# Cross-attention and feed-forward layer: third key part one place up on VectorE, shift rows one score half later, later query projections in other banks

## The chip, the cores and the metric

One core of a Trainium2 chip. The metric is the device time of one execution in microseconds (us); of several executions the median is given. A core has five engines that run their own instruction streams and wait for each other by counting semaphores: TensorE (PE; its weight loads are listed as PEld), VectorE (DVE), ScalarE (ACT), GpSimd (POOL) and SyncE (SP, which issues most DMAs). Matmul results land in PSUM, eight banks of 512 float32 values on each of 128 partitions.

## The reference, cut to what matters

```python
x = x + xattn(ctx, ctx, layernorm(x))   # x (32, 56, 128), ctx (32, 1500, 128), 16 heads of 8
#   k = ctx @ Wk + bk ; v = ctx @ Wv + bv ; q = layernorm(x) @ Wq + bq
#   softmax(q k^T / sqrt(8)) v, then @ Wo + bo
x = x + ffn(layernorm(x))               # expert 1 of 16: relu(x @ W1 + b1) @ W2 + b2
```

All is float32. The gate always picks expert 1, so one expert is computed.

## The kernel before, in words

The kernel works in steps, one for each of the 32 batches and two ahead of them. A step numbered b (from -2 to 31) has three batches in hand at once: it computes scores, exponentials and the weighted sum of values for batch b; the row maxima that the softmax of batch b+1 will subtract, and the values of b+1; and the transposed context and the keys of batch b+2. The end of batch b-1 (its sums, their inverses) is done in step b too. Each engine's order of work in a step is written out by hand, in three slots, and each wait is a semaphore.

**TensorE.** A step has 24 score halves, numbered here s0 to s23, eight to a slot: each multiplies 125 keys with half of the heads (`score`, L498) into one of two PSUM banks. Half s(n) waits until ScalarE has taken the exponential of half n-2, which I call e(n-2). Between the halves stand 24 matmuls for the maxima, m0 to m23 (`score_max`, L467), each into one of three banks, so that m(n) waits for VectorE's reduction r(n-3); the transposes of the context (L428); the keys of batch b+2 in three parts (L443 to L446, here parts 0, 1 and 2); the values in three parts (L455); and the products of probabilities and values (L513). In the last slot, ahead of the third half, `turn_sums` (L522) transposes the sums of batch b-1 into bank 7. It waits for all three low key parts of the step, since key part 2 lies in bank 7 too. Ahead of s22 (the seventh half of the last slot) `shift_rows` (L474) transposes the finished maxima, for use as extra rows of the next batch's query operand. Behind s23 come `spread_inverse` (L530) and the third value part (L455); then the next step begins with its s0.

**VectorE.** The 24 reductions r0 to r23 (L851) make up most of its step: nine in the first slot, ten in the second (r9 to r18), five in the last (r19 to r23). Placed among them by the table `K_LO_AT` are three `store_k_lo` (L869), which subtract the high part of the keys from the sum in PSUM and thereby free the key bank. Part 2 stands at (LAST, 0), between r18 and r19. After r23, `split_shift` (L857 to L863) makes the shift; then VectorE waits for `shift_rowed`, copies three of the four blocks of shift rows into the query operand (L891) and finishes the attention of batch b-1 (L843, L846).

**ScalarE** takes e0 to e23 (L668) and copies context, high key parts and values out of PSUM (L683, L691, L677). Its copy of the fourth block of shift rows (L715) stands between e21 and e22. The next step's s0 waits for all four blocks (`shift_stored`) and for e22, its s1 for e23.

**GpSimd** splits the context into a high and a low part for the next keys (L317, L320), copies the query operand (L332) and issues the small query DMAs (L356); SyncE issues the key DMAs (L260).

**Start-up.** The first step (b = -2) runs on all engines only for batch 0's keys and the first quarter of the queries (`queries(0, 1)`). Then comes `rest` on each engine: TensorE, ScalarE and VectorE project the three other quarters (`queries(1, NQ)`: transposes L381, copies L657, projections L385, high parts L660, low parts L813, each quarter in a bank of its own, 1, 2 and 3), and TensorE and VectorE make two bias rows, spread over all partitions (L393, L395, L396, L821, L823), in bank 4. After that TensorE waits for the bias rows, all low query parts and the split key weights, and step -1 begins with m0, m1 and m2 in banks 2, 3 and 4.

Of the kernel before, what the change touches and what calls it, by code (L numbers as in the profile page):

```python
# [42 lines left out]
def xattn_ffn_kernel(nc, x, ctx, Wk, bk, Wv, bv, Wq, bq, Wo, bo, W1, b1, W2, b2, out):  # L43
    B, SQ, D = x.shape
# [41 lines left out]
                 (1, 1, 1, 1, 1, 0, 0, 0, 0, 0, 0, 0))  # L86
    MX_FIRST = [sum(sum(c) for c in MX_COUNTS[:s]) for s in range(SLOTS + 1)]
    assert MX_FIRST[-1] == MX
    K_LO_AT = {(1, 2): 0, (1, 7): 1, (LAST, 0): 2}
    O_AT = {0: 0, 1: 1, 2: 2}  # L90
    PARTS = ((0, 2), (2, UN))
    CTX_PARTS = ((0, 112), (112, KP))
# [2 lines left out]
    with ExitStack() as es:  # L95
# [58 lines left out]
        A_BANK, B_BANK = 6, 7  # L154
        T_UNIT, K_UNIT, V_UNIT = (A_BANK, B_BANK, A_BANK), (B_BANK, A_BANK, B_BANK), 3 * (A_BANK,)

        OUT_BANK = X_BANK[1:] + (A_BANK, B_BANK)
        PROJ_BANK = (X_BANK[1], X_BANK[2], X_BANK[1], B_BANK)
        HID_BANK = (S_BANK, (X_BANK[0], O_BANK))
# [209 lines left out]
        def _(pe):  # L369
# [5 lines left out]
            def queries(first, last):  # L375

                for n in range(first, last):
                    lo, hi = TB[n]
                    pe.wait_ge(rows_normed, hi)
                    for t in range(lo, hi):  # L380
                        last_t = nc.tensor.transpose(ps[:, n, 128 * (t - lo):128 * (t - lo) + 128], xn[:, t], ident[:])  # L381
                    last_t.then_inc(xn_transposed, 1)
                for n in range(first, last):
                    pe.wait_ge(xnt_stored, n + 1)
                    mm(ps[:, n, 0:QC], wq_sb[:], xn_t[:, QC * n:QC * n + QC],  # L385
                       start=True, stop=True).then_inc(q_projected, 1)

            def rest():
                queries(1, NQ)
                pe.wait_ge(w_loaded, 16 * N_W)  # L390


                mm(ps[0:1, X_BANK[-1], 0:D], bv_sb[:], wo_sb[:], start=True, stop=True).then_inc(attn_row_made, 1)  # L393
                pe.wait_ge(attn_row_stored, 1)
                mm(ps[:, X_BANK[-1], 0:D], ones_row[:], attn_row[:], start=True, stop=True)  # L395
                mm(ps[:, X_BANK[-1], D:2 * D], ones_row[:], b2_row[:], start=True, stop=True).then_inc(rows_spread, 1)  # L396
                pe.wait_ge(rows_stored, 1)
                pe.wait_ge(q_lo_stored, NQ)
                pe.wait_ge(ident_cast, 1)
                pe.wait_ge(wk_split, 2)  # L400

# [13 lines left out]
            def transpose_ctx(b, b2_, u):  # L415
                bank = T_UNIT[u]
                if u == 0:
                    pe.wait_ge(ctx_loaded[b2_.par], 16 * len(CTX_PARTS) * (b2_.k + 1))
                    if inside(b):
                        pe.wait_ge(v_stored, UN * (b.n + 1))  # L420
                    elif inside(b, 1):
                        pe.wait_ge(k_lo_stored, UN * b2_.n)
                elif u == 1 and inside(b, -2):
                    pe.wait_ge(attn_stored, b.n - 1)
                elif u == 2:
                    pe.wait_ge(ctxt_stored, UN * b2_.n + 1)
                for s in range(UT):
                    last = nc.tensor.transpose(ps[:, bank, KP * s:KP * s + KP],  # L428
                                               ctx_rows[:, b2_.par, UT * u + s], ident[0:KP, 0:KP])
                last.then_inc(ctx_transposed, 1)  # L430
# [103 lines left out]
            def step(b, in_first=lambda: None):  # L534
# [19 lines left out]
                for slot in range(SLOTS):  # L554
                    for n in range(SU):
                        if n == (2 if inside(b, 1) else 4):
                            maxima(slot, "sums")
                            if slot == LAST and inside(b, -1):
                                if inside(b, 2):
                                    pe.wait_ge(k_lo_stored, UN * (b2_.n + 1))  # L560
                                turn_sums(bm)
                            maxima(slot, "attend")

                            for t in range(ST):
                                if slot == 0 and inside(b, -1):
                                    attend(bm, KT - ST + t)
                                elif slot and inside(b):
                                    attend(b, ST * (slot - 1) + t)
                        if n == 4:
                            maxima(slot, "early")  # L570
                            products(slot, EARLY)
                            if slot in O_AT and inside(b) and not inside(b, 1):
                                project_rows(O_AT[slot], PROJ_BANK[O_AT[slot]])
                        if n == 6:
                            maxima(slot, "middle")
                            products(slot, MIDDLE)
                        if n in MX_PLACES:
                            maxima(slot, n)
                        if slot == LAST and n == 6 and inside(b, 1):
                            shift_rows(b1_)  # L580
                        if inside(b):
                            score(b, SU * slot + n)
                    if slot == LAST and inside(b, -1):
                        spread_inverse(bm)
                    products(slot, LATE)
                    maxima(slot, "late")
                    if slot == 1:
                        in_first()
# [54 lines left out]
        def _(act):  # L643
# [8 lines left out]
            def queries(first, last):  # L652
                q_flat = q_hi[:].rearrange("p b q -> p (b q)")
                for n in range(first, last):
                    lo, hi = TB[n]
                    act.wait_ge(xn_transposed, n + 1)
                    copy(xn_t[:, 128 * lo:128 * hi], ps[:, n, 0:128 * (hi - lo)]).then_inc(xnt_stored, 1)  # L657
                for n in range(first, last):
                    act.wait_ge(q_projected, n + 1)
                    nc.scalar.activation(q_flat[:, QC * n:QC * n + QC], ps[:, n, 0:QC], ACT.Identity,  # L660
                                         bias=bq_sb[:]).then_inc(q_hi_stored, 1)

            def exponent(b, n):
# [109 lines left out]
        def _(dve):  # L773
# [34 lines left out]
            def queries(first, last):  # L808
                hi_flat = q_hi[:].rearrange("p b q -> p (b q)").bitcast(F32)
                lo_flat = q_lo[:].rearrange("p b q -> p (b q)")  # L810
                for c in range(first, last):
                    dve.wait_ge(q_hi_stored, c + 1)
                    vec.scalar_tensor_tensor(lo_flat[:, QC * c:QC * c + QC], ps[:, c, 0:QC], bq_sb[:],  # L813
                                             hi_flat[:, QC * c:QC * c + QC], ALU.add, ALU.subtract
                                             ).then_inc(q_lo_stored, 1)

            def rest():
                queries(1, NQ)
                dve.wait_ge(w_loaded, 16 * N_W)
                dve.wait_ge(attn_row_made, 1)  # L820
                vec.tensor_tensor(attn_row[:], ps[0:1, X_BANK[-1], 0:D], bo_row[:], ALU.add).then_inc(attn_row_stored, 1)  # L821
                dve.wait_ge(rows_spread, 1)
                vec.tensor_copy(rows_all[:].rearrange("p r d -> p (r d)"),  # L823
                                ps[:, X_BANK[-1], 0:2 * D]).then_inc(rows_stored, 1)

            def store_acc(bm):
                dve.wait_ge(av_done, KT * (bm.n + 1))
# [138 lines left out]
```

## Time and profile before

| | |
|---|---|
| time, median of 3 runs | 855.6 us (854.2 to 856.95) |
| time of the profiled execution | 854.71 us |
| its span, first to last instruction | 853.0 us, 29936 instructions |
| PE busy | 800.5 us, 94% |
| PE weight loads busy | 680.2 us, 80% |
| DVE busy | 676.5 us, 79% |
| ACT busy | 552.7 us, 65% |
| POOL busy | 434.7 us, 51% |
| granted TensorE clock, mean | 0.990 of full speed |

How to read the rows further down. L12 is line 12 of the kernel. In a timeline a row is one instruction, or several alike in a row with their count (x8) and the time from the start of the first to the end of the last. What stands in square brackets is how long the engine had been idle before it, and what ended that. "issue" as a releaser means that the profile shows nothing that the engine waited for. Matmuls overlap: the next one begins before the last has drained, so the starts of the weight loads (PEld) tell the order and the pace of TensorE best. The span leaves out 1.7 us of the profiled execution's own time.

### The profile page before, as it was taken

The numbers are of one execution on the slowest core, as the hardware profiler recorded it, in microseconds if no ns is written. First come the engines' busy times: TensorE is split into PE (matmuls) and PEld (weight loads), VectorE is DVE, ScalarE is ACT, GpSimd is POOL, SyncE is SP. The second block draws the span as 40 slices with busy tenths as digits, with TensorE's granted clock in tenths as the row PEclk, the third lists the DMA queues.
The fourth block names the chain that finished last, engine by engine and source line by source line (L and its number), as shares of the span: only waits on it lengthen the run. The fifth ranks groups of instructions, "written<-read, shape, count | busy, mean of one in ns | idle before, by whom it ended". The sixth has DMA issues, their size and how long they took to land.

```text
span 853.0 us, 29936 instructions
## 1 busy us (share of the span) xinstructions
PE 800.5 (94%) x10221; PEld 680.2 (80%) x10221; DVE 676.5 (79%) x1322; ACT 552.7 (65%) x1116; POOL 434.7 (51%) x692
## 2 busy tenths in 40 slices
PE   4789999999999999999999999999999999999987
PEld 2468888888888888888888888888888888888875
DVE  5777778888787888788778888787888888778845
ACT  3347667676676766767666676676666766666663
POOL 6855455665444656644455555444656644455000
PEclk9889999999999999999999999999999999999999
DMA  7565666555655655565555546655555556555101
GB/s 169 137 157 124 154 147 152 132 129 139 152 124 136 155 142 131 126 151 143 132 145 145 136 108 157 152 128 144 145 143 129 129 148 150 127 134 119 37 3 43
DMA packets 59487, 112.11 MB, mean 131 GB/s; under 512 B 20258, under 2 KB 43172, under 8 KB 59460
## 3 DMA queue, kind: packets, MB, share of 16 engines
q1 hardware_dynamic: 47172, 100.72, 48.3%
q0 software_dynamic: 12288, 11.03, 5.2%
q8 instruction: 16, 0.26, 0.1%
q14 instruction: 11, 0.09, 0.0%
HBM read 26.02 MB, written 0.92 MB: 32 GB/s over the span
## 4 chain that ended last, share of the span: by engine, by line
PE 86%; DVE 6%; issue 3%; ACT 3%; DMA 1%; SPq 0%; ACTq 0%; DVEq 0%
PE ps L467 20%; PE ps L498 19%; PE ps L513 19%; PE ps L455 10%; PE ps L428 5%; DVE k_lo L869 3%; PE ps L443 2%; PE ps L444 2%; PE ps L446 2%; DVE mx L851 2%; ACT probs L668 2%; PE ps L522 2%; PE ps L613 1%; DMA ctx_rows<-in_ctx_dram 1%; PE ps L621 1%
## 5 line engine op out<-in xcount | busy, mean ns | idle before, releaser
L851 DVE TENSOR_REDUCE mx<-ps 112x1 f32<-112x500 f32 x768 | 473.1, 672 | 50.2 <-PE ps L467 43.4
L668 ACT ACTIVATE probs<-ps 125x448 f32<-125x448 f32 x768 | 376.0, 545 | 198.5 <-PE ps L498 197.4
L467 PE MATMUL ps<-k_pack,q_mx 96*112 96x500 f32 x768 | 319.8, 418 | 2.6 <-DVE mx L851 1.4
L498 PEld LDWEIGHTS ps<-q_pack,k_pack 128*125 128x125 f32 x1536 | 266.8, 188 | 45.1 <-ACT probs L668 12.3
L498 PE MATMUL ps<-q_pack,k_pack 128*125 128x224 f32 x1536 | 290.2, 279 | 7.5 <-ACT probs L668 7.4
L356 POOL DMA_DIRECT2D q_mx<-q_diag x384 | 189.1, 500 | 7.0 <-issue 6.4
L513 PE MATMUL ps<-probs,v_ext 125*32 125x112 f32 (+1 forms) x6144 | 167.1, 261 | 0.0
L467 PEld LDWEIGHTS ps<-k_pack,q_mx 96*112 96x112 f32 x768 | 135.7, 177 | 28.5 <-issue 18.7
L513 PEld LDWEIGHTS ps<-probs,v_ext 125*32 125x32 f32 (+1 forms) x6144 | 142.7, 104 | 19.3 <-issue 15.1
L332 POOL CAST q_pack<-q_mx 96x896 fp32r<-96x896 f32 x32 | 29.7, 927 | 226.2 <-PE ps L498 222.1
L320 POOL TENSOR_TENSOR c_lo<-ctx_t,c_hi 128x500 fp32r<-128x500 f32 x93 | 117.0, 1258 | 17.1 <-POOL c_hi L317 17.1
L317 POOL CAST c_hi<-ctx_t 128x500 fp32r<-128x500 f32 x93 | 55.8, 600 | 97.0 <-ACT ctx_t L683 86.9
L455 PE MATMUL ps<-wv_sb,ctx_t 128*125 128x128 f32 x768 | 102.2, 276 | 0.7 <-DVE k_lo L869 0.7
L455 PEld LDWEIGHTS ps<-wv_sb,ctx_t 128*125 128x125 f32 x768 | 92.2, 189 | 1.1 <-DVE k_lo L869 1.1
L691 ACT ACTIVATE k_hi<-ps,bk_sb 128x500 fp32r<-128x500 f32 x96 | 65.0, 677 | 26.7 <-PE ps L446 23.8
L677 ACT COPY v_ext<-ps 125x512 f32<-125x512 f32 x96 | 56.2, 586 | 31.7 <-PE ps L455 31.6
L869 DVE SCALAR_TENSOR_TENSOR k_lo<-ps,bk_sb,k_hi 128x500 fp32r<-128x500 f32 x96 | 70.0, 730 | 0.0
L830 DVE COPY acc_sb<-ps 128x224 f32<-128x224 f32 x32 | 12.5, 391 | 62.7 <-PE ps L513 62.7
L683 ACT COPY ctx_t<-ps 128x500 f32<-128x500 f32 x96 | 52.3, 578 | 14.2 <-PE ps L428 10.4
L428 PE MATMUL ps<-ident,ctx_rows 125*128 125x125 f32 x384 | 52.8, 274 | 4.7 <-DMA ctx_rows<-in_ctx_dram 4.7
L428 PEld LDWEIGHTS ps<-ident,ctx_rows 125*128 125x128 f32 x384 | 46.2, 142 | 10.2 <-issue 5.3
L891 DVE CAST q_pack<-ps 32x224 fp32r<-32x224 f32 x96 | 37.1, 386 | 19.0 <-PE ps L474 17.0
(86 smaller groups left out, 470.5 us busy)
## 6 DMA issues: line engine op xcount, KB each, us to landing
k_pack<-k_hi SPq DMA_DIRECT2D x256, 125.0 KB, 2.4
ctx_rows<-in_ctx_dram SPq DMA_DIRECT2D x32, 672.0 KB
k_pack<-k_lo SPq DMA_DIRECT2D x128, 125.0 KB, 2.4
k_pack<-k_hi SPq DMA_DIRECT2D x256, 62.5 KB, 2.0
q_mx<-q_diag POOLq DMA_DIRECT2D x384, 28.0 KB, 1.7
k_pack<-k_lo SPq DMA_DIRECT2D x128, 62.5 KB, 2.0
ctx_rows<-in_ctx_dram SPq DMA_DIRECT2D x32, 78.0 KB
x_sb<-in_x_dram SPq DMA_DIRECT2D x1, 896.0 KB, 5.7
```

The costliest lines, as they stand in the source:

```text
L320: nc.gpsimd.tensor_tensor(c_lo[:, cols], ctx_t[:, b2_.par, cols], c_hi[:, cols].bitcast(F32), ALU.subtract).then_inc(c_lo_made, 1)
L356: pool.dma_start(q_mx[R * term:R * term + R, b2_.par, g].bitcast(F32), q_diag[R * g:R * g + R, part].rearrange("p i q -> p (i q)").bitcast ...
L428: last = nc.tensor.transpose(ps[:, bank, KP * s:KP * s + KP], ctx_rows[:, b2_.par, UT * u + s], ident[0:KP, 0:KP])
L455: last = mm(ps[0:KP, V_UNIT[u], D * s:D * s + D], ctx_t[:, b1_.par, KP * t:KP * t + KP], wv_sb[:], start=True, stop=True)
L467: mm(ps[0:PC, X_BANK[n % len(X_BANK)], 0:UC], q_mx[:, b1_.par, p // 2, PC * (p % 2):PC * (p % 2) + PC], k_pack[0:3 * R, b1_.par, p // 2, U ...
L498: last = mm(ps[0:KP, banks[n % len(banks)], GC * g:GC * g + GC], k_pack[:, b.par, 2 * half + g, KP * t:KP * t + KP], q_pack[:, b.par, 2 * ...
L513: last = mm(ps[R * j:R * j + hi - lo, O_BANK, PC * i:PC * i + PC], v_ext[:, b.par, t, j, lo:hi], probs[0:KP, 2 * (t % RING) + j // 2, GC * ...
L668: nc.scalar.activation(probs[0:KP, 2 * (t % RING) + half], ps[0:KP, score_banks(b)[n % len(score_banks(b))], 0:HALF], ACT.Exp, scale=SCALE ...
L677: copy(dst, src).then_inc(v_stored, 1)
L691: nc.scalar.activation(k_hi[:, UC * u:UC * u + UC], ps[:, K_UNIT[u], 0:UC], ACT.Identity, bias=bk_sb[:]).then_inc(k_hi_stored, 1)
L851: vec.tensor_reduce(mx[:, n % PAIRS, n // PAIRS:n // PAIRS + 1], ps[0:PC, X_BANK[n % len(X_BANK)], 0:UC], AX.X, ALU.max).then_inc(max_redu ...
L869: vec.scalar_tensor_tensor(k_lo[:, cols], ps[:, K_UNIT[u], 0:UC], bk_sb[:], k_hi[:, cols].bitcast(F32), ALU.add, ALU.subtract).then_inc(k_ ...
```

## The change

There are three parts. First, the table `K_LO_AT` has low key part 2 at (1, 9) instead of (LAST, 0): VectorE does it ahead of r18, not behind it. Second, TensorE runs `shift_rows` ahead of s23 (the eighth half of the last slot) instead of ahead of s22. ScalarE's copy of the fourth block keeps its place between e21 and e22, and VectorE's order around the three others is the same. Third, in the start-up the later query quarters use banks 1, 6 and 0 instead of 1, 2 and 3. The product `bv @ wo` is issued ahead of them, the spreading of the bias rows stands between the second and the third quarter's projections, and VectorE makes the bias rows before its low query parts. TensorE's wait for all low query parts moves from the end of `rest` to the first context transpose of step -1, so that m0 to m2 stand ahead of it; a wait for the first two low key parts is added, since the third quarter uses bank 6.

```diff
--- before.py
+++ after.py
@@ -86,7 +86,7 @@
                  (1, 1, 1, 1, 1, 0, 0, 0, 0, 0, 0, 0))
     MX_FIRST = [sum(sum(c) for c in MX_COUNTS[:s]) for s in range(SLOTS + 1)]
     assert MX_FIRST[-1] == MX
-    K_LO_AT = {(1, 2): 0, (1, 7): 1, (LAST, 0): 2}
+    K_LO_AT = {(1, 2): 0, (1, 7): 1, (1, 9): 2}
     O_AT = {0: 0, 1: 1, 2: 2}
     PARTS = ((0, 2), (2, UN))
     CTX_PARTS = ((0, 112), (112, KP))
@@ -154,6 +154,7 @@
         A_BANK, B_BANK = 6, 7
         T_UNIT, K_UNIT, V_UNIT = (A_BANK, B_BANK, A_BANK), (B_BANK, A_BANK, B_BANK), 3 * (A_BANK,)
 
+        Q_BANK = (S_BANK[0], S_BANK[1], A_BANK, S_BANK[0])
         OUT_BANK = X_BANK[1:] + (A_BANK, B_BANK)
         PROJ_BANK = (X_BANK[1], X_BANK[2], X_BANK[1], B_BANK)
         HID_BANK = (S_BANK, (X_BANK[0], O_BANK))
@@ -378,24 +379,26 @@
                     lo, hi = TB[n]
                     pe.wait_ge(rows_normed, hi)
                     for t in range(lo, hi):
-                        last_t = nc.tensor.transpose(ps[:, n, 128 * (t - lo):128 * (t - lo) + 128], xn[:, t], ident[:])
+                        last_t = nc.tensor.transpose(ps[:, Q_BANK[n], 128 * (t - lo):128 * (t - lo) + 128], xn[:, t], ident[:])
                     last_t.then_inc(xn_transposed, 1)
                 for n in range(first, last):
+                    if n == 2:
+                        pe.wait_ge(attn_row_stored, 1)
+                        mm(ps[:, X_BANK[-1], 0:D], ones_row[:], attn_row[:], start=True, stop=True)
+                        mm(ps[:, X_BANK[-1], D:2 * D], ones_row[:], b2_row[:], start=True, stop=True
+                           ).then_inc(rows_spread, 1)
                     pe.wait_ge(xnt_stored, n + 1)
-                    mm(ps[:, n, 0:QC], wq_sb[:], xn_t[:, QC * n:QC * n + QC],
+                    mm(ps[:, Q_BANK[n], 0:QC], wq_sb[:], xn_t[:, QC * n:QC * n + QC],
                        start=True, stop=True).then_inc(q_projected, 1)
 
             def rest():
+                pe.wait_ge(w_loaded, 16 * N_W)
+
+
+                mm(ps[0:1, X_BANK[-1], 0:D], bv_sb[:], wo_sb[:], start=True, stop=True).then_inc(attn_row_made, 1)
+                pe.wait_ge(k_lo_stored, 2)
                 queries(1, NQ)
-                pe.wait_ge(w_loaded, 16 * N_W)
-
-
-                mm(ps[0:1, X_BANK[-1], 0:D], bv_sb[:], wo_sb[:], start=True, stop=True).then_inc(attn_row_made, 1)
-                pe.wait_ge(attn_row_stored, 1)
-                mm(ps[:, X_BANK[-1], 0:D], ones_row[:], attn_row[:], start=True, stop=True)
-                mm(ps[:, X_BANK[-1], D:2 * D], ones_row[:], b2_row[:], start=True, stop=True).then_inc(rows_spread, 1)
                 pe.wait_ge(rows_stored, 1)
-                pe.wait_ge(q_lo_stored, NQ)
                 pe.wait_ge(ident_cast, 1)
                 pe.wait_ge(wk_split, 2)
 
@@ -420,6 +423,7 @@
                         pe.wait_ge(v_stored, UN * (b.n + 1))
                     elif inside(b, 1):
                         pe.wait_ge(k_lo_stored, UN * b2_.n)
+                        pe.wait_ge(q_lo_stored, NQ)
                 elif u == 1 and inside(b, -2):
                     pe.wait_ge(attn_stored, b.n - 1)
                 elif u == 2:
@@ -576,7 +580,7 @@
                             products(slot, MIDDLE)
                         if n in MX_PLACES:
                             maxima(slot, n)
-                        if slot == LAST and n == 6 and inside(b, 1):
+                        if slot == LAST and n == 7 and inside(b, 1):
                             shift_rows(b1_)
                         if inside(b):
                             score(b, SU * slot + n)
@@ -654,10 +658,10 @@
                 for n in range(first, last):
                     lo, hi = TB[n]
                     act.wait_ge(xn_transposed, n + 1)
-                    copy(xn_t[:, 128 * lo:128 * hi], ps[:, n, 0:128 * (hi - lo)]).then_inc(xnt_stored, 1)
+                    copy(xn_t[:, 128 * lo:128 * hi], ps[:, Q_BANK[n], 0:128 * (hi - lo)]).then_inc(xnt_stored, 1)
                 for n in range(first, last):
                     act.wait_ge(q_projected, n + 1)
-                    nc.scalar.activation(q_flat[:, QC * n:QC * n + QC], ps[:, n, 0:QC], ACT.Identity,
+                    nc.scalar.activation(q_flat[:, QC * n:QC * n + QC], ps[:, Q_BANK[n], 0:QC], ACT.Identity,
                                          bias=bq_sb[:]).then_inc(q_hi_stored, 1)
 
             def exponent(b, n):
@@ -810,18 +814,18 @@
                 lo_flat = q_lo[:].rearrange("p b q -> p (b q)")
                 for c in range(first, last):
                     dve.wait_ge(q_hi_stored, c + 1)
-                    vec.scalar_tensor_tensor(lo_flat[:, QC * c:QC * c + QC], ps[:, c, 0:QC], bq_sb[:],
+                    vec.scalar_tensor_tensor(lo_flat[:, QC * c:QC * c + QC], ps[:, Q_BANK[c], 0:QC], bq_sb[:],
                                              hi_flat[:, QC * c:QC * c + QC], ALU.add, ALU.subtract
                                              ).then_inc(q_lo_stored, 1)
 
             def rest():
-                queries(1, NQ)
                 dve.wait_ge(w_loaded, 16 * N_W)
                 dve.wait_ge(attn_row_made, 1)
                 vec.tensor_tensor(attn_row[:], ps[0:1, X_BANK[-1], 0:D], bo_row[:], ALU.add).then_inc(attn_row_stored, 1)
                 dve.wait_ge(rows_spread, 1)
                 vec.tensor_copy(rows_all[:].rearrange("p r d -> p (r d)"),
                                 ps[:, X_BANK[-1], 0:2 * D]).then_inc(rows_stored, 1)
+                queries(1, NQ)
 
             def store_acc(bm):
                 dve.wait_ge(av_done, KT * (bm.n + 1))
```

## Rows read from the trace of the kernel before

**Rows 1.** The page: the chain that ended last, shares of the span by engine.

```profile
PE 86%; DVE 6%; issue 3%; ACT 3%; DMA 1%; SPq 0%; ACTq 0%; DVEq 0%
```

**Rows 2.** Waits: who waited for whom; us in total, times, longest.

```profile
PE ps L522 <- DVE k_lo L869: 16.3, 29, 0.6
...
PE ps L498 <- ACT probs L668: 7.4, 31, 0.2
```

**Rows 3.** Timeline, one middle step: start us, us, engine, line, count [idle before].

```profile
409.17 0.68 ACT L691 ACTIVATE k_hi<-ps,bk_sb 128x500 fp32r<-128x500 f32 x1
...
409.66 1.25 DVE L851 TENSOR_REDUCE mx<-ps 112x1 f32<-112x500 f32 x2
...
411.19 0.68 DVE L851 TENSOR_REDUCE mx<-ps 112x1 f32<-112x500 f32 x1 [0.28 <-PE ps L467]
...
411.55 0.18 PEld L467 LDWEIGHTS ps<-k_pack,q_mx 96*112 96x112 f32 x1
...
411.79 0.73 DVE L869 SCALAR_TENSOR_TENSOR k_lo<-ps,bk_sb,k_hi 128x500 fp32r<-128x500 f32 x1
...
412.64 0.18 PEld L522 LDWEIGHTS ps<-ident,acc_sb 128*112 128x112 f32 x2 [0.91 <-issue]
...
412.80 0.18 PEld L467 LDWEIGHTS ps<-k_pack,q_mx 96*112 96x112 f32 x1
```

**Rows 4.** Timeline, the end of the step of rows 3.

```profile
416.64 0.52 PEld L498 LDWEIGHTS ps<-q_pack,k_pack 128*125 128x125 f32 x4
...
416.95 0.59 ACT L677 COPY v_ext<-ps 125x512 f32<-125x512 f32 x1 [0.27 <-PE ps L455]
...
417.37 0.30 PEld L474 LDWEIGHTS ps<-ident_r,shift 112*128 112x128 f32 x2 [0.21 <-DVE shift L863]
417.43 0.99 ACT L668 ACTIVATE probs<-ps 125x448 f32<-125x448 f32 x2
...
417.84 1.22 DVE L891 CAST q_pack<-ps 32x224 fp32r<-32x224 f32 x3 [0.53 <-PE ps L474]
418.03 0.73 PEld L498 LDWEIGHTS ps<-q_pack,k_pack 128*125 128x125 f32 x4 [0.37 <-ACT probs L668]
...
418.44 0.34 ACT L715 CAST q_pack<-ps 32x224 fp32r<-32x224 f32 x1
...
418.99 1.05 PE L455 MATMUL ps<-wv_sb,ctx_t 128*125 128x128 f32 x8
...
419.76 0.51 PEld L498 LDWEIGHTS ps<-q_pack,k_pack 128*125 128x125 f32 x4
```

**Rows 5.** The chain that ended last, start-up: start us, us, what.

```profile
29.13 0.64 ACT q_hi L660
...
30.72 0.48 PE ps L395 x2
...
32.47 6.53 DVE mx L851 x11
```

**Rows 6.** Timeline, start-up.

```profile
33.11 0.55 POOL L337 TENSOR_TENSOR q_diag<-q_lo,head_mask 128x224 fp32r<-128x224 f32 x1
...
34.09 0.60 POOL L317 CAST c_hi<-ctx_t 128x500 fp32r<-128x500 f32 x1 [0.43 <-issue]
...
36.32 0.18 PEld L467 LDWEIGHTS ps<-k_pack,q_mx 96*112 96x112 f32 x1
...
44.67 0.68 DVE L851 TENSOR_REDUCE mx<-ps 112x1 f32<-112x500 f32 x1 [0.28 <-PE ps L467]
```

**Rows 7.** Busy times by stretch, with the granted clock (PEclk).

```profile
32.50:52.80 20.30, 16.00 (x71) 10.62 (x70) 18.57 (x33) 5.17 (x9) 14.40 (x24) 0.89 0.54 143
...
101.00:790.00 689.00, 665.89 (x8856) 575.23 (x8848) 562.66 (x1064) 468.96 (x954) 371.74 (x588) 1.00 0.56 138
```

**Rows 8.** Timeline, the first shift rows and what follows them.

```profile
50.35 0.50 PEld L474 LDWEIGHTS ps<-ident_r,shift 112*128 112x128 f32 x2 [1.95 <-DVE shift L863]
...
50.82 2.02 PE L455 MATMUL ps<-wv_sb,ctx_t 128*125 128x128 f32 x8
```

More of the change, by code:

```diff
@@ L817, in rest @@
             def rest():
-                queries(1, NQ)
                 dve.wait_ge(w_loaded, 16 * N_W)
@@ L824, in rest @@
                                 ps[:, X_BANK[-1], 0:2 * D]).then_inc(rows_stored, 1)
+                queries(1, NQ)
             def store_acc(bm):
```

## The prediction

> **What bounds the kernel now.** I read the page's chain first [rows 1]: 86% of it is TensorE, so a step ends when TensorE has issued its work, and only what makes TensorE stand still, or wait longer, moves the time. Then the table of waits [rows 2]: TensorE's largest single wait is that of `turn_sums` for low key part 2, 16.3 us in 29 steps, 0.56 us each. The next is that of a score half for an exponential, 0.24 us once in each of 31 steps. Then I followed one middle step in the timeline; its neighbours repeat it. The reader is to see two places in it. Around `turn_sums` [rows 3], VectorE does r16 and r17 until 410.91, stands still for 0.28 us because m18 is not there yet, does r18 until 411.87 and only then part 2, until 412.52; TensorE has had nothing to do since m20, whose weights were loaded from 411.55. At the end of the step [rows 4], TensorE stands between s21 and the shift rows, before s22, and again before s23 (four loads without a stop take 0.51 or 0.52 us, those of s22 and s23 took 0.73).
>
> **First part: part 2 ahead of r18.** It removes and adds no instruction. Its input, high key part 2, is ready at 409.17 + 0.68 = 409.85 [rows 3], long before VectorE is free at 410.91, so part 2 runs from about 410.85 to 411.58, and fills the 0.28 us in which VectorE stood still. `turn_sums` can go as soon as TensorE gets there, about 411.7; the 0.56 us are gone. What is late next is r18: it moves from 411.87 to about 411.48 + 0.68 = 412.16, and m21, behind `turn_sums`, waits for it. With the 0.05 us or so that TensorE takes to react, m21's weights load at about 412.2 instead of 412.80 [rows 3]. The gain in this step is 0.6 us, its whole wait, so r18 takes nothing of it back. Behind m21 TensorE issues everything by its own order, and VectorE's next work (r22) waits for TensorE, so the gain reaches the end of the step. Over the 29 steps that have such a wait I take the sum of the waits: -16.3 us. The bounds: 14.5 us (0.5 a step, if the reaction to r18 costs 0.06 more) and 17.4 us (0.6 a step).
>
> **Second part: shift rows behind s22.** The same instructions in another order. Before, the shift rows' two loads (0.30 us) lay inside a wait: s22 cannot start before e20 is done, and that hangs on the value copy at 416.95 and on e20 behind it, neither of which changes. So s22 still loads at 418.03 [rows 4]; the shift rows now come behind its two loads (0.11 us each), at about 418.25 to 418.47. That is where s23 stood waiting for e21, done at 417.43 + 0.99 = 418.42. So s23, `spread_inverse` and the value part keep their places, and TensorE loses nothing there. What is late next is the reader of the shift rows. From the first load of the shift rows to the first VectorE copy were 417.84 - 417.37 = 0.47 us; behind s22 the matmuls follow in a full pipe, and I take 0.49. The copies then run from 418.74 for 1.22 us, to 419.96, instead of to 419.06. The next step's s0 waits for them. It loaded at 419.76, 0.70 us behind the copies; now it loads at about 420.02. That is 0.26 us later, on TensorE's path, in each step with shift rows and scores, 0 to 30: 31 x 0.26 = +8.1 us. ScalarE's own copy (0.34 us, at 418.44 before) moves to 418.74 to 419.08 and pushes e22 and e23 by 0.3 us, to 420.1; s1, two loads behind s0, comes at 420.24 and doesn't feel it. `store_attn` on VectorE moves back too, but nothing that s0 or s1 waits for stands behind it. The bounds of the price: nothing, if the copies land in time; and 0.9 a step (28 us), if all of their delay reached s0. I take 0.26, since both ends of the 0.70 us of cover stand in the rows. Below nothing it can't go: s22 and s23 keep their releasers.
>
> **Third part: the start-up.** The chain there went from the last high query part, done at 29.77, over two low parts, the bias row, four small matmuls and the spread rows to r0 at 32.47 [rows 5]. After the change the bias row is made while TensorE still projects. The four small matmuls now stand among the projections and push the last quarter by about 0.4 us (two of them took 0.48 with their drain). VectorE then ends with the last low query part, about 29.77 + 0.4 + 0.03 + 0.68 = 30.9, and m0 to m2 are ready by then: r0 starts about 1.6 us earlier, and so does the first context transpose, which waits for the same event. But GpSimd has nothing new: it ends its query products at 33.11 + 0.55 = 33.66 whatever TensorE does, because they stand behind a copy that waits for query DMAs, and its first split, at 34.09, can only come 0.4 us earlier [rows 6]. Key part 0 waits for that split, and m8 stands behind it on TensorE: 36.32 becomes 35.9, and r8 (32.47 + 8 x 0.586 = 37.16) starts about 36.55. So 0.6 us of the 1.6 are left, and the 0.28 us before r18 [rows 6] go as in a middle step: -0.9 us. Bounds: 0 and -1.9.
>
> **Sum.** -16.3 + 8.1 - 0.9 = -9.1 us. The profiled execution took 854.7 us, so 845.6; the median before is 0.9 us above it, so 846.5 us.
>
> **A rule that speaks against it.** In the middle stretch the granted clock was 1.00, the 2.4 GHz level, although the loads stopped for 0.91 us ahead of `turn_sums` in each step [rows 3, 7]. After the 1.95 us stop before the first shift rows the value part took 2.02 us instead of 1.05 [rows 4, 8], in a stretch with a mean of 0.89: the 1.2 GHz level. The change moves stops together: from the end of s21's loads, 416.64 + 0.52 = 417.16, to s22 at 418.03 TensorE now loads nothing for 0.87 us. That is under the 0.91 that cost nothing, and the 0.91 is gone. The Trainium skill ("TensorE: Matmul & The Clock Gate", section "Part 1: The HAM clock gate") says that the array's default state is the throttled one and that activity releases it; by that rule a longer stop at the same place in each step could bring the low clock back. This is rival E.
>
> **The rivals.**
> - A, the forecast: 846.5 us, and 842 to 852 by the bounds of its parts (0.5 to 0.6 gained and 0.2 to 0.35 lost a step, 0 to -1.9 at the start).
> - B, the copies land in time and the shift rows cost nothing: -16.3 - 0.9, so 838.4 us. For it: the loss is a third of the copies' delay, so 0.26 us of other slack would hide it. Against: s0 stood directly behind the value part's loads, without a stop.
> - C, on the other side: the wait for key part 2 turns into one for r18. m21 and all behind it wait for r18, which the move puts later. If that took all of the gain, the shift rows' price would stand alone: +8.1 - 0.9, so 862.8 us. It decides from where r18 ends 0.6 us later than I place it, about 412.75. Against: r18 has m18 since 411.19, and only the 0.73 us of part 2 stand ahead of it.
> - D, the shift rows' 0.30 us of loads no longer lie in a wait, and s23 moves back by them: 0.56 a step, 17.4 us, which eats the first gain: 855.8 us, no change. For it: the stop before s23 is only 0.2 us. Against: it opens where the shift loads now lie, and e21 ends only at 418.42.
> - E, the clock: if the value part after the longer stop ran at the low level in each step, 31 x (0.26 + 0.97) - 17.2 = +20.9, so 876.5 us.
>
> **How the numbers follow.** Chances: A 0.69, B 0.10, D 0.08, C 0.10, E 0.03. No change means within 0.3% (2.6 us), about what a measurement of this kernel can tell. A, B and 0.01 of D's 0.08 give faster 0.80; the rest of D is the same, 0.07; C and E slower, 0.13. The range, 838 to 854, holds A whole and B, 0.79, and the near edge of D.
>
> **What would show it.** Step by step in the new profile: the wait of L522 for L869 is gone, and m21 follows `turn_sums` within about 0.2 us (C: a wait of L467 for L851 of 0.5 us or more there). L474 loads without a stop behind s22, and s23 behind it at its old distance from s22 (D: 0.3 more). The three copies of L891 end about 1.9 us behind s22's load, and s0 shows a stop of about 0.26 us, released by L891 (B: none). The value part takes 1.05 us and the middle stretch has a clock of 1.00 (E: neither). r0 starts near 30.9 and r8 near 36.6. A middle step is 0.3 us shorter than before. The prediction is wrong if s0's stop is far from 0.26 us, or if another wait appears in the middle steps.

## The result, and the profile after

The changed kernel takes 847.1 us (median; 846.7 to 848.7) beside 856.0 us for the kernel before in the same runs: a ratio of 0.990, with a 95% interval of 0.988 to 0.992. The forecast was 846.5 us. The profiled execution took 847.4 us with a span of 845.6 us, 7.4 us less than the span before. In the lines that follow, the code of TensorE, VectorE and ScalarE for the steps stands four lines lower than before (that of GpSimd one): L522 is now L526, L498 is L502, L467 is L471, L851 is L855, L869 is L873.

The page's chain that ended last, after, which answers [rows 1]:

```profile
PE 85%; ACT 6%; DVE 4%; issue 2%; DMA 1%; ACTq 1%; SPq 0%; POOL 0%; POOLq 0%
```

TensorE still sets the end. VectorE's share fell from 6% to 4%, ScalarE's doubled. The table of waits after (who waited for whom; us in total, times, longest), which answers [rows 2]:

```profile
PEld ps L502 <- ACT probs L672: 34.1, 62, 0.9
...
PE ps L502 <- ACT probs L672: 21.4, 31, 0.7
```

The row of 16.3 us, `turn_sums` waiting for low key part 2, has no successor. The row of 7.4 us has grown to 21.4, which alone would read as a loss of 14 us. It isn't one. Before, TensorE stopped ahead of the shift rows (0.21 us), ahead of s22 (0.37) and shortly ahead of s23, whose stop lies inside the 0.73 us of loads. Now the first two and the 0.30 us of shift loads between them are one stop of 0.88 us ahead of s22, and the shift loads lie where s23 had waited, as the next view shows. It is a middle step after, in the timeline (start us, us, engine, line, count [idle before]), and answers [rows 3, 4]:

```profile
408.39 0.73 DVE L873 SCALAR_TENSOR_TENSOR k_lo<-ps,bk_sb,k_hi 128x500 fp32r<-128x500 f32 x1
...
409.04 2.42 DVE L855 TENSOR_REDUCE mx<-ps 112x1 f32<-112x500 f32 x4
...
409.13 0.18 PEld L471 LDWEIGHTS ps<-k_pack,q_mx 96*112 96x112 f32 x1
...
409.25 0.34 PEld L526 LDWEIGHTS ps<-ident,acc_sb 128*112 128x112 f32 x2
...
409.76 0.17 PEld L471 LDWEIGHTS ps<-k_pack,q_mx 96*112 96x112 f32 x1 [0.17 <-DVE mx L855]
...
413.90 0.59 ACT L681 COPY v_ext<-ps 125x512 f32<-125x512 f32 x1 [0.26 <-PE ps L459]
...
414.99 0.29 PEld L502 LDWEIGHTS ps<-q_pack,k_pack 128*125 128x125 f32 x2 [0.88 <-ACT probs L672]
...
415.20 0.30 PEld L478 LDWEIGHTS ps<-ident_r,shift 112*128 112x128 f32 x2
...
415.42 0.30 PEld L502 LDWEIGHTS ps<-q_pack,k_pack 128*125 128x125 f32 x2
...
415.68 1.22 DVE L895 CAST q_pack<-ps 32x224 fp32r<-32x224 f32 x3 [1.41 <-PE ps L478]
...
416.04 0.98 ACT L672 ACTIVATE probs<-ps 125x448 f32<-125x448 f32 x2
...
417.02 0.51 PEld L502 LDWEIGHTS ps<-q_pack,k_pack 128*125 128x125 f32 x4 [0.22 <-ACT probs L672]
```

Read it from the top. Part 2 now stands ahead of r18 and `turn_sums` follows m20 without a stop. From m20's loads to m21's it takes 0.63 us, where before it took 1.25 (411.55 to 412.80). What is late next is r18, which holds m21 for 0.17 us. At the end of the step, s22 stands 1.09 us behind the start of the value copy, before 1.08. The shift loads follow s22 at once, and s23 is 0.43 us behind s22, before 0.44. The copies end at 416.90 and s0 loads at 417.02, 2.03 us behind s22; before it was 1.73. So the second part costs 0.30 us in each step, and the stop ahead of s0 (0.22) is new. The neighbouring steps show the same.

From b=1's shift rows to b=29's, 28 steps, the kernel before took 786.13 - 97.71 = 688.42 us and the changed one 779.55 - 99.41 = 680.14: 8.28 us less, 0.30 a step. That is nearly the whole result.

### The profile page after: what moved, and what is told of

It is laid out like the page before. It is cut to its first block, busy times and chain, and to the rows that moved or that the text cites. A ratio compares the mean times of both kernels' runs of the same rounds, so it can differ in the third digit from the quotient of the medians.

```text
span 845.6 us, 29936 instructions
## 1 busy us (share of the span) xinstructions
PE 794.4 (94%) x10221; PEld 679.3 (80%) x10221; DVE 674.5 (80%) x1322; ACT 556.0 (66%) x1116; POOL 435.6 (52%) x692
## 4 chain that ended last, share of the span: by engine, by line
PE 85%; ACT 6%; DVE 4%; issue 2%; DMA 1%; ACTq 1%; SPq 0%; POOL 0%; POOLq 0%
PE ps L471 23%; PE ps L502 20%; PE ps L517 19%; PE ps L459 7%; ACT probs L672 5%; PE ps L432 5%; PE ps L447 2%; PE ps L450 2%; PE ps L448 2%; DVE mx L855 2%; PE ps L526 1%; DVE probs L797 1%; PE ps L617 1%; PE ps L625 1%; PE ps L478 1%
## 5 line engine op out<-in xcount | busy, mean ns | idle before, releaser
L855 DVE TENSOR_REDUCE mx<-ps 112x1 f32<-112x500 f32 x768 | 470.1, 670 | 37.5 <-PE ps L471 30.5
L471 PE MATMUL ps<-k_pack,q_mx 96*112 96x500 f32 x768 | 320.8, 420 | 2.0 <-DVE mx L855 1.5
L502 PEld LDWEIGHTS ps<-q_pack,k_pack 128*125 128x125 f32 x1536 | 267.3, 189 | 63.5 <-ACT probs L672 34.1
L502 PE MATMUL ps<-q_pack,k_pack 128*125 128x224 f32 x1536 | 290.8, 279 | 23.1 <-ACT probs L672 21.4
L471 PEld LDWEIGHTS ps<-k_pack,q_mx 96*112 96x112 f32 x768 | 136.2, 177 | 32.7 <-issue 18.4
L321 POOL TENSOR_TENSOR c_lo<-ctx_t,c_hi 128x500 fp32r<-128x500 f32 x93 | 117.1, 1259 | 17.1 <-POOL c_hi L318 16.7
L695 ACT ACTIVATE k_hi<-ps,bk_sb 128x500 fp32r<-128x500 f32 x96 | 65.0, 677 | 28.0 <-PE ps L450 24.5
L873 DVE SCALAR_TENSOR_TENSOR k_lo<-ps,bk_sb,k_hi 128x500 fp32r<-128x500 f32 x96 | 69.8, 728 | 0.0
L687 ACT COPY ctx_t<-ps 128x500 f32<-128x500 f32 x96 | 52.4, 578 | 12.2 <-PE ps L432 8.6
```

The source lines that it names most:

```text
L321: nc.gpsimd.tensor_tensor(c_lo[:, cols], ctx_t[:, b2_.par, cols], c_hi[:, cols].bitcast(F32), ALU.subtract).then_inc(c_lo_made, 1)
L471: mm(ps[0:PC, X_BANK[n % len(X_BANK)], 0:UC], q_mx[:, b1_.par, p // 2, PC * (p % 2):PC * (p % 2) + PC], k_pack[0:3 * R, b1_.par, p // 2, U ...
L502: last = mm(ps[0:KP, banks[n % len(banks)], GC * g:GC * g + GC], k_pack[:, b.par, 2 * half + g, KP * t:KP * t + KP], q_pack[:, b.par, 2 * ...
L695: nc.scalar.activation(k_hi[:, UC * u:UC * u + UC], ps[:, K_UNIT[u], 0:UC], ACT.Identity, bias=bk_sb[:]).then_inc(k_hi_stored, 1)
L855: vec.tensor_reduce(mx[:, n % PAIRS, n // PAIRS:n // PAIRS + 1], ps[0:PC, X_BANK[n % len(X_BANK)], 0:UC], AX.X, ALU.max).then_inc(max_redu ...
L873: vec.scalar_tensor_tensor(k_lo[:, cols], ps[:, K_UNIT[u], 0:UC], bk_sb[:], k_hi[:, cols].bitcast(F32), ALU.add, ALU.subtract).then_inc(k_ ...
```

## The experiments

**One part alone, and two together (E1 to E4).** The theory: the parts add up, key part 2 gains about 17 us, the shift rows lose about 9, the start-up does little. The rival: the moves need each other.

E1, the key part alone:

```
-    K_LO_AT = {(1, 2): 0, (1, 7): 1, (LAST, 0): 2}
+    K_LO_AT = {(1, 2): 0, (1, 7): 1, (1, 9): 2}
```

> The kernel before with low key part 2 ahead of r18 alone. Theory (the parts add up: the key's place gains 0.59 us in each of 29 steps, the shift rows' place costs 0.30 in each of 31): 17 us below before, about 838.5 us, 8 to 9 us below the whole change; no stop before s0. Rival (the two moves need each other, since TensorE, freed of its wait at turn_sums, would only wait longer for the shift at its old place): not below the whole change, 847 us or more, with a stop of over 0.5 us before L474.

Measured: 839.9 us, ratio 0.980 (0.976 to 0.983). The step, from shift rows to shift rows, is 24.0 us, where it was 24.5 to 24.6. The end of a step of E1, timeline:

```profile
411.00 0.30 PEld L474 LDWEIGHTS ps<-ident_r,shift 112*128 112x128 f32 x2 [0.20 <-DVE shift L863]
...
411.67 0.73 PEld L498 LDWEIGHTS ps<-q_pack,k_pack 128*125 128x125 f32 x4 [0.38 <-ACT probs L668]
...
413.40 0.52 PEld L498 LDWEIGHTS ps<-q_pack,k_pack 128*125 128x125 f32 x4
```

s0 loads 1.73 us behind s22 and without a stop, as in the kernel before. The key part needs nothing else of the change, and alone it is worth nearly twice what the whole change is.

E2, the shift rows alone:

```
-                        if slot == LAST and n == 6 and inside(b, 1):
+                        if slot == LAST and n == 7 and inside(b, 1):
                             shift_rows(b1_)
```

> The kernel before with the shift rows ahead of s23 alone. Theory: 31 x 0.30 = 9 us above before, about 865 us, with a stop of 0.2 to 0.3 us before s0 in each step and the wait at turn_sums as before. Rival (the move fills a stop and costs nothing by itself): 855 to 856 us or less, no stop before s0.

Measured: 865.8 us, ratio 1.010 (1.007 to 1.014). Its table of waits, two rows:

```profile
PE ps L498 <- ACT probs L668: 21.5, 31, 0.7
...
PE ps L522 <- DVE k_lo L869: 16.3, 29, 0.6
```

The wait for key part 2 is untouched, and the wait that grew in the changed kernel has grown here in the same way; s0 stops for 0.22 us here too. So the second part takes 5.6 to 12.2 us by the interval, with the middle, 8.8, near 31 x 0.30 = 9.3.

E3, the start-up alone (`Q_BANK`, the bias rows among the projections, `rest` in its new order, and nothing else of the diff):

> The kernel before with the new start-up alone. Theory (the reordering brings r23 of step -1 about 1 us earlier, and the low clock that follows the stop before the first shift rows gives it back in step 0): between 1 us below and 1.5 us above before, with r23 ending near 48 us of the span against 48.9 and a granted clock under 0.8 somewhere between 53 and 62 us. Rival (the forecast's own step: the start-up gains 0.9 us and nothing takes it back): 0.9 us below before, with the middle steps starting 0.9 us earlier.

Measured: 855.6 us, ratio 0.9995 (0.997 to 1.002). Neither reading is excluded; a gain of more than 2.4 us is. The signs that the theory named did not show in E3's profile: r23 ended at 48.77 us, not near 48, and its clock was 0.89 from 53 to 57 us and 1.00 from 57 to 62. The shift rows of b=1 came at 96.97, 0.74 us ahead of the kernel before, which is near the rival's 0.9; the section on the prediction shows why one profile does not settle this.

E4, key part and start-up, the change without its second part:

```
-                        if slot == LAST and n == 7 and inside(b, 1):
+                        if slot == LAST and n == 6 and inside(b, 1):
```

> The whole change without the move of the shift rows. Theory: 29 x 0.59 below before and 0 to 1.5 for the start-up, 838 to 840 us, 8 to 9 us below the whole change. Rival (the two moves need each other): 847 us or more.

Measured: 843.6 us, ratio 0.982 (0.978 to 0.986), with executions from 838.4 to 845.5. The steps of its profile are those of E1 (24.0 us), so what is above the expectation there lies in the start-up. The last section shows where.

**What holds s0 (E5, E6).** The timeline names ScalarE's last exponential, done at 417.02, as what released s0. The forecast had said VectorE's copies, done at 416.90. In the code s0 waits for all four blocks and for e22, not for e23, and e22 ended some 0.4 us earlier (416.04 + 0.54); but the profile puts a wait for several events down to the one that came last, so it can't tell these apart. E5 gives VectorE all four blocks; ScalarE's block and its wait go (their lines stand further down in the edit and are not shown):

```
-    SHIFT_PIECES = ((0, 1, 2), (3,))
+    SHIFT_PIECES = ((0, 1, 2, 3),)
...
```

> The changed kernel with all four blocks of shift rows copied by VectorE; ScalarE copies none and goes from e21 straight to e22. Theory (s0's stop is set by VectorE's copies): a fourth copy of 0.42 us, s0 0.4 later in 31 steps, 12 us above the changed kernel, about 859 us, and s0's stop near 0.6 us. Rival (the profile's releaser of s0, ScalarE's e23, is what sets it, through the block that ScalarE copies ahead of e22): e22 and e23 end 0.36 earlier and s0's stop goes, 7 us below the changed kernel, about 840 us.

Measured: 861.9 us, ratio 1.007 (1.006 to 1.009), 14.8 us above the changed kernel. A step of E5, timeline (VectorE's lines stand where they stood before the change):

```profile
421.47 0.98 ACT L672 ACTIVATE probs<-ps 125x448 f32<-125x448 f32 x2 [0.21 <-PE ps L502]
...
421.56 1.65 DVE L891 CAST q_pack<-ps 32x224 fp32r<-32x224 f32 x4 [1.41 <-PE ps L478]
...
423.34 0.51 PEld L502 LDWEIGHTS ps<-q_pack,k_pack 128*125 128x125 f32 x4 [0.66 <-issue]
423.35 0.69 PE L502 MATMUL ps<-q_pack,k_pack 128*125 128x224 f32 x4 [0.47 <-DVE q_pack L891]
```

The exponentials end 0.76 us ahead of the copies here (422.45 and 423.21), and s0 goes with the copies: the copies are 0.43 us longer than after the change, and the stop grew from 0.22 to 0.66. s0 follows the copies' end by 0.13 us here and by 0.12 after the change. The copies set s0. 31 x 0.44 = 13.6 us is the loss, a little more than the 12 expected; where the last microsecond of the 14.8 went stays open.

E6 gives each engine two blocks:

```
-    SHIFT_PIECES = ((0, 1, 2), (3,))
+    SHIFT_PIECES = ((0, 1), (2, 3))
```

> The changed kernel with two blocks copied by VectorE and two by ScalarE. Theory: VectorE's copies end 0.42 earlier, but e22 and e23 end 0.37 later, and s1, two loads behind s0, now waits for e23: 0.2 us more a step, 6 us above the changed kernel, about 853 us. Rival (e23 sets s0): 0.37 more a step, 11 us above, about 858 us.

Measured: 853.5 us, ratio 0.997 (0.996 to 0.998), so some 6 us worse than the changed kernel. A step of E6, timeline:

```profile
416.48 0.29 PEld L502 LDWEIGHTS ps<-q_pack,k_pack 128*125 128x125 f32 x2 [0.88 <-ACT probs L672]
...
417.16 0.70 ACT L719 CAST q_pack<-ps 32x224 fp32r<-32x224 f32 x2 [0.30 <-PE ps L478]
417.17 0.80 DVE L895 CAST q_pack<-ps 32x224 fp32r<-32x224 f32 x2 [1.42 <-PE ps L478]
...
417.89 0.98 ACT L672 ACTIVATE probs<-ps 125x448 f32<-125x448 f32 x2
...
418.48 0.73 PEld L502 LDWEIGHTS ps<-q_pack,k_pack 128*125 128x125 f32 x4 [0.19 <-ACT probs L672]
```

VectorE's copies are out of the way at 417.97, and s0 still loads 2.00 us behind s22. ScalarE's second copy has pushed its two exponentials back. One takes 0.54 us, so the first (e22) ends at about 418.43; s0 follows 0.05 us later, and s1 waits for the second (e23): the four loads of s0 and s1 take 0.73 us in place of 0.51. That 0.22 is the step's loss (24.51 us a step beside 24.29). s0 loads ahead of the end of e23 (418.87), as the code has it, so it cannot be e23 that holds s0, here or after the change. With the shift rows behind s22 neither engine has room for the block that the other gives up; three and one is the better split of the three tried.

**The start-up stretch (E7, E8).** In the profiled execution after the change the first shift rows came 0.6 us earlier, and yet b=1's shift rows came late. The busy times by stretch show step 0 of the kernel before and after. A row has the stretch, its length, the busy times of PE, PEld, DVE, ACT and POOL with their counts, then the granted clock, and last the DMA engines' share and GB/s. The kernel before:

```profile
49.00:53.00 4.00, 2.65 (x12) 2.65 (x13) 2.38 (x6) 0.77 (x3) 1.26 (x3) 0.50 0.81 187
53.00:57.00 4.00, 4.00 (x23) 3.39 (x22) 2.17 (x4) 3.32 (x7) 0.16 (x1) 0.73 0.39 97
57.00:62.00 5.00, 5.00 (x80) 4.36 (x82) 4.89 (x9) 4.06 (x9) 4.46 (x6) 1.00 0.65 179
```

and the changed kernel:

```profile
49.00:53.00 4.00, 2.89 (x16) 2.41 (x16) 1.79 (x5) 1.65 (x4) 0.64 (x2) 0.77 0.75 171
53.00:57.00 4.00, 4.00 (x18) 3.65 (x18) 2.06 (x4) 2.35 (x5) 0.54 (x1) 0.50 0.40 98
57.00:62.00 5.00, 5.00 (x50) 4.29 (x53) 4.54 (x8) 4.23 (x9) 4.46 (x6) 0.90 0.69 190
...
101.00:780.00 679.00, 658.50 (x8812) 572.59 (x8811) 558.62 (x1062) 470.23 (x950) 372.41 (x588) 1.00 0.57 140
```

In both, TensorE is at the low level for part of step 0, at another place in each. From the first shift rows to the first product of probabilities and values it took 10.34 us before and 11.71 after. The theory: the stop ahead of the first shift rows (2.46 us) brings the low level, and the profile shows one of several outcomes. One thing speaks against the stop as the whole cause: in the kernel before, the clock was already 0.51 from 48.30 to 50.30 us, so it fell as the stop began (48.40) and not behind it. E7 fills that stop, in step -1 alone, with nine matmuls into a score bank that is written again before it is read:

```
             def shift_rows(b1_):
+                if not inside(b1_, -1):
+                    for _ in range(9):
+                        mm(ps[:, S_BANK[1], 0:UC], wk_hi[:], c_hi[:, 0:UC], start=True, stop=True)
                 pe.wait_ge(shift_split, b1_.n + 1)
```

> The changed kernel with nine more key matmuls in the stop before the first shift rows (step -1 alone), written to a score bank that is overwritten before it is read. Theory (the low clock of step 0 follows that stop of 2.5 us): no stretch at the low clock between 49 and 62 us, and the first value products (L517) 1.5 to 2.5 us nearer to the first shift rows than the 11.7 us of the changed kernel; 1.5 to 2.5 us faster, 845 us. Rival (the low clock comes from something else): still 11 us or more, and a clock under 0.9 there.

Measured: 847.5 us, ratio 0.990 (0.988 to 0.991), no different from the changed kernel; the 845 of the theory did not come. The stretch behind the shift rows was short (9.04 us), but this execution had a clock of 0.68 between 16 and 32 us, where the changed kernel's profile had 0.89. The same edit was run again beside the changed kernel itself:

> The changed kernel once more, beside the same with the nine matmuls, on one chip. Both theories: 847 us.

> The changed kernel with the nine key matmuls in the stop before the first shift rows, once more. The first time its step 0 ran at the high clock and was 2.7 us shorter, but its time was that of the changed kernel. Theory A (the gain in step 0 is real, and that profile lost it earlier in its start-up by chance, at the low clock between 16 and 32 us): 1.5 to 2.7 us below the changed kernel beside it. Theory B (the nine matmuls cost elsewhere in the start-up what they save): the same as the changed kernel, within 0.8 us.

Measured: 849.2 us (0.992, 0.990 to 0.994) for the changed kernel and 846.6 (0.990, 0.988 to 0.991) with the fill. The same stretch of E7's second run:

```profile
49.00:62.00 13.00, 12.30 (x132) 10.22 (x131) 10.33 (x18) 8.70 (x18) 7.68 (x12) 1.00 0.61 155
```

The clock is 1.00 and the stretch from shift rows to products is 9.05 us, beside 10.25 in the changed kernel's second profile (11.71 in its first). What the fill does to the stretch is plain: none of the four profiles with it has the low level between 49 and 62 us, and each of the ten without it has. What it does to the total, 2.6 us less in this pair, lies within the intervals, which overlap.

E8 is E1 with the same nine matmuls, E1 having the better order of the steps:

> The kernel before with the key part's new place alone and the same nine matmuls. Theory: as much below the key part alone as the fill gains in the changed kernel, 1.5 to 2.5 us, 838 us. Rival (the low clock comes from something else): 840 us as without them.

Measured: 836.7 us, ratio 0.978 (0.976 to 0.980): the fastest kernel of this case, clearly ahead of both the kernel before and the changed one.

**The two memsets (E9, E10).** E4's profile showed a VectorE cast in the start-up that took twice its usual time. E9 is E1 with one wait more, so that GpSimd's second memset lets that cast through:

```
             for par in range(2):
+                if par:
+                    pool.wait_ge(mask_made, 1)
                 nc.gpsimd.memset(k_pack[3 * R:128, par].bitcast(F32), 1.0).then_inc(k_ones_made, 1)
```

> The kernel before with the key part's new place, and GpSimd's second long memset (the rows of ones in the key operand) behind VectorE's mask. Theory (what makes some executions 3 to 6 us longer is VectorE's first cast, which stands still for one or for both of GpSimd's memsets, 5.2 or 10.2 us): the cast takes 5.2 us in the profile, no execution is over 842 us, median 839 to 840 us. Rival (the long executions have another cause): some at 843 to 846 us as before.

> The same with the nine key matmuls in the stop before the first shift rows. Theory: the key part's gain, no long start-up and no low clock in step 0 together: 836 to 837.5 us, the fastest of all these kernels, all executions within 2 us. Rival (the fill gives nothing by itself): 839 to 840 us.

Measured: E9 839.3 us (0.980, 0.978 to 0.982), and E10, which is E9 with the fill, 838.8 (0.979, 0.977 to 0.981). E9's cast took its short time, 5.20 us, but so did the cast of E1's own profile, and only one of E1's six executions was above 842. So neither the profile nor the times tell E9 from E1. E10 missed its expectation by 1.3 us: the stretch after the first shift rows was right (9.17 us, clock 1.00), and its profile shows a clock of 0.90 in an earlier stretch, 32 to 49. That does not explain the miss, since E8's profile has 0.80 there, at 838.3 us beside E10's 838.8. Over the four pairs with and without the fill the ratio is lower with it each time, by 0.0006 to 0.0021; no single pair settles it.

## Why the prediction was right, and where it was not

**Key part 2: right.** The wait of `turn_sums` is gone, r18 is what is late next, and m21 moved up by 0.62 us in this step and 0.56 in the next (the steps before the change alternate between two lengths), where 0.6 was forecast. That is 29 x 0.59 = 17.1 us, 0.8 more than the 16.3 that went into the sum. E1 took 14.2 to 20.3 us off by its interval, around the forecast 16.3. The point that rival C turned on, r18 taking over the wait, shows as a stop of 0.17 us, not 0.5.

**Shift rows: right in mechanism, a little small in size.** s22, s23, `spread_inverse` and the value part kept their places to 0.01 us, and the delay came through VectorE's copies, as E5 and E6 show. The price is 0.30 us, not 0.26. In the sum, s0 was taken to follow the copies within 0.06 us; it follows them by 0.12 (416.90 to 417.02). The copies themselves ended 0.02 us nearer to s22 than forecast (1.91 against 1.93), so 0.04 is left, 31 x 0.04 = 1.2 us. The rows had the larger figure: `turn_sums` loaded 0.12 us behind the end of VectorE's part 2 (412.52 to 412.64) [rows 3]. The forecast's sign for this step, "released by L891", was missed: the profile names the exponential, and the code and the experiments showed which it was. Rival D is refuted by s23's distance, rival B by the stop.

**The clock in the middle: rival E did not come.** TensorE stops for 0.88 us ahead of s22 in each step, and the granted clock from 101 to 780 is 1.00, the 2.4 GHz level. The Trainium skill ("TensorE: Matmul & The Clock Gate", section "Part 1: The HAM clock gate") calls the throttled state the default; stops of this size did not bring it back here. The value part behind s23 took 1.05 us as before.

**The start-up: the step that failed.** Up to r23 it went as forecast in the profiled execution. These pieces of the chain after (start us, us, what) answer [rows 5, 6]:

```profile
30.96 1.77 DVE mx L855 x3
...
34.35 1.25 POOL c_lo L321
...
35.64 0.50 PE ps L450
...
36.41 1.85 DVE mx L855 x3
```

r0 starts at 30.96 (forecast 30.9). GpSimd's split holds the gain back as forecast, key part 0 (L450) waits for it, and r8 starts at 36.41 (forecast 36.55). Behind r23 the kernel was 1.1 us ahead (47.84 against 48.96). What the term left out came then, in the timeline after:

```profile
47.84 0.18 DVE L861 TENSOR_REDUCE neg_max<-mx 112x8 f32<-112x24 f32 x1
48.05 1.11 DVE L865 CAST shift<-neg_max 112x8 fp32r<-112x8 f32 x1
...
49.72 0.30 PEld L478 LDWEIGHTS ps<-ident_r,shift 112*128 112x128 f32 x2 [2.46 <-DVE shift L867]
```

The small cast of the shift took 1.11 us beside GpSimd's work on the queries, where it had taken 0.60, so 0.6 us of the 1.1 were left at the first shift rows (49.72 against 50.35). Then step 0 took 11.71 us instead of 10.34 up to the first products. At b=1's shift rows, which stand 0.87 us later in the step by the second part itself, the profiled execution was 99.41 - 0.87 - 97.71 = 0.83 us late, where 1.2 early was forecast (0.9 of the start-up and 0.3 of one step). This execution then adds up to 0.8 late here, 8.3 gained in the 28 steps and 0.1 lost behind them: -7.4 us.

So the term that failed is the -0.9: it had nothing for what VectorE and the clock do between r23 and b=1, and it took its start from one execution. That start is no firmer: in the second profile of the changed kernel r0 stood at 33.15 and r8 at 38.19, both later than in the kernel before, with a clock of 0.71 between 16 and 32 us, where the first had 0.89. There b=1's shift rows came 99.79 - 0.87 - 97.71 = 1.21 us late; in E3's profile they came 0.74 early. Whether the start-up term is truly a gain, the runs don't say: E3's interval goes from a gain of 2.4 us to a loss of 1.6.

That the median came out 0.6 us from the forecast is in part luck. In the steps, the key part's larger gain and the shift rows' larger price nearly cancel (8.28 us in 28 steps, forecast 28 x 0.30 = 8.4), and the start-up moves the total by a microsecond or two from one execution to the next: the second measurement of the same kernel, 849.2 us, lies 2.7 from the forecast.

## What to carry to other kernels

When a change has several parts, price each by the wait that ends last at its own place, and run each alone: here one part was worth nearly twice the whole, and another took half of it back. A small matmul that is moved from one stop into another costs its own engine nothing there, but it is not free by that; follow its reader to the next thing that waits for it, since the delay shows up there and possibly under another name. Where an engine waits for several producers and two of them end about 0.1 us apart, see in the code which it waits for, and make one of them longer, before you believe the name in the profile.

## What the runs showed of the hardware

In the start-up a VectorE cast stood for as long as one of GpSimd's memsets ran, or two. The first cast of the start-up, in the kernel before:

```profile
4.83 5.20 DVE L803 CAST ident_r<-ident 128x128 fp32r<-128x128 f32 x1 [4.83 <-POOL mask_parts L299]
```

The same in E4's profiled execution, one of its longer ones:

```profile
4.83 10.24 DVE L807 CAST ident_r<-ident 128x128 fp32r<-128x128 f32 x1 [4.83 <-POOL mask_parts L300]
...
4.86 10.13 POOL L304 MEMSET k_pack<- 32x6000 f32 x2
```

And in E9, with a wait between the memsets:

```profile
4.85 5.20 DVE L805 CAST ident_r<-ident 128x128 fp32r<-128x128 f32 x1 [4.85 <-POOL mask_parts L299]
4.87 5.09 POOL L305 MEMSET k_pack<- 32x6000 f32 x1
...
10.13 5.09 POOL L305 MEMSET k_pack<- 32x6000 f32 x1 [0.17 <-DVE head_mask L806]
```

The cast ends with the first memset (10.03, in E9 10.05 behind 9.96) or with the second (15.07 behind 14.99), and in E4 the first shift rows then come at 55.59, where the other profiles have 49.7 to 52.2. E4's is the only profile of the fourteen in which the cast stood for both; with the memsets back to back, as in E4, it stood for one in all others. So E9 does not show that its wait is what made the cast short. The Trainium skill ("SBUF — State Buffer", section "SBUF: two separate sides") says that GpSimd and a VectorE instruction in a mode with two ports share a pair of ports, that whichever starts first holds it for its whole instruction, and that the other waits. That this cast is in such a mode, no run here shows; by that rule, with the memset holding the pair, the cast would end just behind a memset, and the trace agrees in its ends. It does not agree in the order: the cast's start stands 0.02 to 0.03 us ahead of the memset's. That this explains all of the longer executions was not shown.

The granted clock after the start-up's long stop differs between executions of one program: from 49 to 62 us it was 0.74 in the changed kernel's first profile and 0.87 in its second, and the stretch from the first shift rows to the first products took 11.71 and 10.25 us. Over all kernels it took 9.7 to 11.7 us in the ten profiles without the fill, and 9.04 to 9.17 in the four with it. A gain of a microsecond ahead of such a stretch cannot be seen in one execution.
